# Four-layer graph network with normalized residuals: the second group of the last layer starts its mean, square and root at other steps

### What is the reference?

```
def _L2_gnn_ref(t, x, A):                      # third layer
    Ax = A @ x
    outer = R_CONST * jnp.sum(x * Ax, axis=1, keepdims=True)
    return F_CONST - B_CONST * x - outer

def _L3_gnn_ref(input, adj, weight, bias):     # fourth layer
    support = input @ weight
    mask = (adj != 0).astype(support.dtype)
    rank = jnp.cumsum(mask, axis=1)
    deg = rank[:, -1:]
    k = jnp.minimum(deg, float(MAX_NEIGH))
    pos = rank - (deg - k)
    w = mask * jnp.where(pos > 0, DECAY ** (k - pos), 0.0)
    return w @ support + bias

x = _layernorm(x + _L2_gnn_ref(L2_gnn_t, x, adj), axis=-1)
x = _layernorm(x + _L3_gnn_ref(x, adj, L3_gnn_weight, L3_gnn_bias), axis=-1)
```

### Which lines change?

The step at which a stage falls due for group i is n = 8 i + d - 12. The change adds to that, for group 1 alone, the numbers of the table `SECOND`. `T_ROOT` and `T_INVERSE` are both 6, so that the one entry moves both.

```diff
         (T_TURN, T_PRODUCT, T_OUTER, T_CENTER, T_SQUARE, T_VAR, T_ROOT, T_INVERSE, T_XT, T_XT_OUT,
          T_XW, T_HIGH, T_LOW) = -1, 0, 1, 3, 4, 5, 6, 6, 8, 9, 10, 11, 12
 
+        SECOND = {T_OUTER: 4, T_CENTER: 2, T_SQUARE: 2, T_VAR: 1, T_ROOT: 1, T_XT: 1}
+
         def due(n, d):
 
-            i, off = divmod(n + LEAD - d, KB)
-            return [i] if off == 0 and 1 <= i < NB else []
+            return [i for i in range(1, NB) if n + LEAD - d - (SECOND.get(d, 0) if i == 1 else 0) == KB * i]
```

### Where does the old version spend its time?

One profiled execution on the slowest core, in us unless ns is written; L12 is line 12 of the kernel. 1 busy time (PEld: TensorE's weight loads), 2 busy tenths in 40 slices (PEclk: granted clock), 3 DMA queues, 4 the chain that ended last, 5 costly groups with the idle time before them and its releaser, 6 DMA issues.

```text
span 1098.6 us, 42005 instructions
## 1 busy us (share of the span) xinstructions
PE 1053.3 (96%) x16560; PEld 683.0 (62%) x16560; DVE 887.3 (81%) x1495; ACT 652.4 (59%) x1614; POOL 60.4 (5%) x137
## 2 busy tenths in 40 slices
PE   7889999999999978999999999999989999999996
PEld 6566666666666655656666666666556565655654
DVE  5998999999999975567887878787788667667675
ACT  2776878787878753323232332323367778788785
POOL 3000000000000001101010110101001000000000
PEclk9999999999999999999999999999999999999998
DMA  9999999999999716888989898989380594444301
GB/s 276 356 354 326 357 362 360 363 364 361 363 363 361 235 38 194 272 282 256 310 273 311 275 309 271 308 275 298 82 160 1 119 217 98 96 96 96 72 0 24
DMA packets 266955, 261.84 MB, mean 238 GB/s; under 512 B 26221, under 2 KB 266901, under 8 KB 266901
## 3 DMA queue, kind: packets, MB, share of 16 engines
q1 hardware_dynamic: 265936, 260.97, 77.9%
q10 hardware_dynamic: 964, 0.15, 0.1%
HBM read 232.25 MB, written 27.53 MB: 236 GB/s over the span
## 4 chain that ended last, share of the span: by engine, by line
PE 91%; DVE 4%; ACT 3%; issue 2%; ACTq 0%; POOL 0%; DVEq 0%; POOLq 0%
PE ps L500 31%; PE ps L542 25%; PE ps L718 8%; PE ps L752 7%; PE ps L754 7%; PE ps L555 7%; PE ps L493 1%; PE ps L526 1%; ACT at L999 1%; PE ps L725 1%; ACT ez L801 1%; DVE at L1095 1%; PE ps L479 1%; DVE hT L1103 1%; PE ps L687 0%
## 5 line engine op out<-in xcount | busy, mean ns | idle before, releaser
L1095 DVE STREAM_TRANSPOSE at<-nat 128x1024 f32<-128x1024 f32 x380 | 436.7, 1209 | 44.4 <-PE ps L555 41.9
L500 PE MATMUL ps<-nat,ez 128*64 128x256 f32 x3200 | 357.7, 382 | 3.6 <-issue 3.1
L542 PE MATMUL ps<-at,xT 32*64 32x512 f32 x3840 | 334.1, 594 | 2.2 <-issue 2.2
L542 PE MATMUL ps<-at,tv 32*64 32x512 f32 x1280 | 322.7, 594 | 0.0
L500 PEld LDWEIGHTS ps<-nat,ez 128*64 128x64 f32 x3200 | 231.3, 137 | 116.4 <-issue 10.3
L999 ACT ACTIVATE at<-ps 128x512 int16<-128x512 f32 (+1 forms) x480 | 218.5, 530 | 58.1 <-PE ps L754 57.7
L1402 DVE CAST wr<-at 128x512 fp32r<-128x512 bf16 (+1 forms) x480 | 172.8, 391 | 74.6 <-ACT at L999 52.5
L846 ACT ACTIVATE work<-at 128x1280 bf16<-128x1280 f32 x154 | 193.4, 1258 | 0.5
L835 ACT ACTIVATE xT<-tv 32x128 f32<-32x128 f32 x480 | 147.5, 307 | 38.5 <-DVE tv L1258 31.4
L555 PEld LDWEIGHTS ps<-at,xT 32*64 32x64 f32 x3840 | 122.3, 131 | 59.8 <-issue 55.5
L542 PEld LDWEIGHTS ps<-at,xT 32*64 32x64 f32 x3840 | 117.4, 131 | 39.7 <-issue 39.4
(11 more groups left out here) (145 smaller groups left out, 646.1 us busy)
## 6 DMA issues: line engine op xcount, KB each, us to landing
nat<-in_adj SPq DMA_DIRECT2D x390, 512.0 KB, 7.4
mask_t<-hT SPq DMA_DIRECT2D x80, 320.0 KB, 7.1
nat<-mask_t SPq DMA_DIRECT2D x64, 320.0 KB, 6.8
at<-mask_t SPq DMA_DIRECT2D x16, 320.0 KB, 10.0
xa<-in_x SPq DMA_DIRECT2D x5, 256.0 KB, 4.8
ez<-xb SPq DMA_DIRECT2D x16, 80.0 KB, 2.2
out_x<-xa SPq DMA_DIRECT2D x16, 80.0 KB, 2.0
W<-in_L_gnn_W_u ACTq DMA_DIRECT2D x2, 16.0 KB, 3.7
```

The costliest lines, as they stand in the source:

```text
L500: return mm(tacc[h * F:(h + 1) * F, 0:PW], ez[:, k, :], nat[:, k, :], start=opens, stop=(k >= K - 2), skip_group_check=True)
L542: last = mm(hacc[h * F:(h + 1) * F, q * BANK:(q + 1) * BANK], x_of_quadrant(par_, q, x, j), cols[:, h, :, :], start=(first and c == 0), st ...
L1095: V.transpose(quad[par_][:, :, GK * grp:GK * (grp + 1), :].rearrange("p c k a -> p k c a"), nat[:, GK * grp:GK * (grp + 1), :].rearrange(" ...
```

### How fast was the old version?

| | before |
|---|---|
| median of 3 runs | 1102.12 us (1101.36 to 1102.85) |
| the profiled execution's own time | 1100.35 us |
| its span in the profile | 1098.6 us |
| granted TensorE clock, mean over the span | 0.992 of full speed |
| PE busy | 1053.3 us, 96% of the span |
| DVE busy | 887.3 us, 81% |
| ACT busy | 652.4 us, 59% |
| share of PE in the chain that ended last | 91% (DVE 4%, ACT 3%, issue 2%) |

### Faster or slower?

Run time stayed within half a per cent, down by 0.31%.

| | before | after |
|---|---|---|
| median of 15 runs each | 1103.13 us | 1099.70 us |
| lowest and highest | 1099.78 to 1107.26 us | 1097.09 to 1102.98 us |
| the profiled execution's own time, its span | 1100.35 us, 1098.6 us | 1099.02 us, 1097.1 us |
| PE busy in the profile | 1053.3 us | 1056.9 us |

The ratio is 0.9969, with a 95% interval from 0.9956 to 0.9982. The kernel is faster by 3.4 us between the medians, 2.0 to 4.9 us by the interval.

The account below looks back on a forecast made before the run. PE was taken to bound the kernel where the change acts, except for one gap. Removing 3.4 us and giving back 1.1 left 2.3 us less, 1099.8 us, with 8 chances in 10 between 1098.8 and 1101.4.

Parts of the forecast that it names:

- The gap removed: PE's idle time before step 2's counts goes; they start near 803.2 us instead of 806.6, 3.4 us off the path.
- The loss at the weights of step 2: DVE's 2.55 us chain delays step 2's casts; PE waits about 0.8 us, plus some 0.3 as casts are slower than matmuls.
- the casts' pace: At step 2's weights, DVE's casts run slower than PE's matmuls, adding some 0.3 us to PE's wait.
- Variance and root fall into DVE's slack: After the square, group 1's variance and root on DVE fit its slack; the turn a step later still finds its group.
- The sum: Last layer: 3.4 us gained less 1.1 lost gives 2.3 us, kept to the end because PE stays busy behind it.
- The way to a slower kernel: PE waits for chain, square, sum and inverse root in turn, 4.7 us against 3.4: 1103.4 us; slower by over 0.2%: 0.05.
- The square was hidden: Group 1's square, 0.63 us on ACT, ends near 807.1 us, just in time for the bits step 4's counts need.

### Why was the prediction right in its time, and where its sum missed?

The prediction was 1099.8 us, 2.3 us less, with 52% for a gain over 0.2%. Measured were 1103.13 us before and 1099.70 after in one comparison (ratio 0.9969 [0.9956, 0.9982]) and 1102.96 and 1100.67 in a second one (0.998 [0.996, 0.9999]). That 1099.8 lies so close to 1099.70 is luck: the prediction started from 1102.12 us, the median of three runs of the kernel before, and the 15 runs gave 1103.13. What can be judged is the 2.3 us, against 2.2 us in the traces.

**The main cause.** PE had a gap of 3.4 us ahead of the counts of step 2 in the last layer. ACT's queue held the square of group 1 ahead of the weight bits of step 1, the square waited for DVE's outer sum, mean and subtraction, and PE's next counts wait for those bits. With the square behind the bits of step 2 the gap is gone: step 2's counts start 1.67 us after step 1's instead of 5.26. With the square behind step 1's bits only, ahead of step 2's, the gap came back one step later, 2.75 us long, and the kernel took 1103.48 us against 1102.96 (PE was still 0.6 to 0.8 us ahead behind that gap; then TensorE's granted clock fell to half, 1.2 GHz, for some 3 us). With ACT's order changed alone and DVE's left as it was, PE kept 1.9 of the 2.2 us.

**The gap removed: right, and a little larger.** It was put at PE's idle time, 3.4 us; PE was 3.6 us ahead at steps 2 and 3, as without a wait the counts start 0.16 us before the matmuls ahead of them end.

**The loss at the weights of step 2: right, and a little smaller.** The prediction had DVE's chain of 2.55 us stand between the casts of step 1 and those of step 2, with a loss of 0.8 us for the wait and 0.3 for the casts' pace. The chain took 2.54 us (803.82 to 806.36), and PE's lead fell by about 1.0 us, from 3.63 at step 3 to 2.65 at step 4: the weights started 0.86 us late, and the casts' pace took 0.12 us, not 0.3. With the chain cut to one block of eight, 1.1 us long, the lead did not fall between these steps.

**"Variance and root fall into DVE's slack": this step failed.** They made DVE late for the casts of step 4, and the end of the inverse root releases GpSimd's multiplication of the group (1.28 us) right as those casts start. One of them took 1.27 us instead of 0.43. Before, a cast of step 3 was as slow beside the same multiplication (1.27 us), but it was done when PE came to it; now PE waited, and lost 0.4 us. With the multiplication cut to one block the three casts took 1.06 us instead of 1.81, and from step 4 to step 6 PE took 3.78 us instead of 4.23, against 3.81 before. With the chain cut instead and the multiplication left whole, it took 3.92 us. So it takes both, a late DVE and the slow cast. The sum should have been 3.6 - 1.0 - 0.4 = 2.2 us. The prediction's 2.3 came near it because the gap was taken 0.2 us too small and the first loss 0.1 too large, which all but covers the missed 0.4; that is luck.

The Trainium skill, "SBUF — State Buffer", section "Who interferes with whom", says that a VectorE cast in a mode that uses both ports and a GpSimd instruction take a shared pair of ports by turns, each for a whole instruction, and that whichever comes second is fully blocked. The trace agrees: the cast that started at 809.99 us ended at 811.26, 0.28 us behind the end of GpSimd's instruction (810.98), while the cast that had started ahead of GpSimd's instruction took its usual 0.43 us. Which mode the casts ran in no row shows.

**The way to a slower kernel was not taken.** It had PE wait for chain, square, sum and inverse root one after the other, 4.7 us. The square was hidden: it ended at 807.02 us, and the counts of step 4, which want the bits behind it, started at 807.98 without a wait.

**What stays open.** The traces place 2.2 us between step 1 and the end of the last weights; the first comparison measured 3.4 us, the second 2.3. Both intervals hold 2.2, and no source for more was found behind step 1; ahead of it the executions scatter too much to tell. That the removed gap had also slowed TensorE's clock was ruled out in so far as four traces of the kernel before show the clock at full speed behind it.

### What carries over to other kernels?

In this kernel's queues an instruction that waits for another engine holds back what stands behind it, whoever wants that: the square waited 3.9 us for DVE, and TensorE stood idle for 3.4 us for the bits behind it. Place such an instruction behind the work that the bounding engine waits for, and check that its own producer isn't placed so that only the wait changes its name; here ACT's order gave 1.9 us and DVE's another 0.3. When a queue is packed more tightly, look at what its last operation releases: a multiplication on GpSimd that had cost PE nothing cost 0.4 us once the cast beside it was urgent.

A gain of 0.2% is hard to see in medians when executions of one kernel scatter over 7 us (1099.34 to 1106.95). Distances from a step just ahead of the change agree within 0.15 us between traces with a like clock there, and show each term of the sum.

### What did the runs show of the hardware?

- TensorE's clock does not follow the length of a wait alone. Behind PE's gap of 3.3 to 3.6 us ahead of step 2 it stayed at full speed in four of four traces of the kernel before; behind a shorter one of 2.75 us, ahead of step 3 in the kernel with the square one step earlier, it fell to half (0.50 to 0.52 in 2 us stretches) in two of two, for some 3 us, and from step 3 to step 6 PE took 1.6 us longer (7.59 and 7.49 against 5.93). Ahead of step 1, behind a stretch of 2 us in which PE was busy for 0.5 to 0.7 us in all four traces of before, the clock fell to half in three and stayed at 1.00 in the fourth. Why they differ wasn't tried.
- The scatter goes with the clock: from 400 to 500 us the mean granted clock was 0.98 in a trace of 1100.00 us and 0.93 in one of 1104.69 us, of one and the same kernel; of its 31 executions in one comparison, the six with the highest mean clock (0.992 or more) took at most 1101.96 us and the seven with the lowest (0.988 or less) at least 1103.69.
- One cast of 128x512 elements took 0.43 us alone and 1.27 us when it started inside a GpSimd multiplication of two inputs that took 1.28 us.
